# A series product placed behind the C product of its step, and a capped exponential placed one slot later

### Which function is being tuned?

```python
for i in range(nl):
...
    xc = _silu(xc)
    dbc = jnp.einsum('bld,ed->ble', xc, W_x[i])
    delta, Bm, Cm = jnp.split(dbc, [rk, rk + n], axis=-1)
    delta = jax.nn.softplus(jnp.einsum('blr,dr->bld', delta, W_dt[i]) + b_dt[i])
    A = -jnp.exp(A_log[i])
    deltaA = jnp.exp(delta[..., None] * A)
    BX = (delta * xc)[..., None] * Bm[:, :, None, :]
    _, hs = jax.lax.associative_scan(combine, (deltaA, BX), axis=1)
    y = jnp.einsum('bldn,bln->bld', hs, Cm) + D[i] * xc
    out = jnp.einsum('bld,ed->ble', y * _silu(z), W_out[i])
    x = x + out
```

### Which lines change?

In GpSimd's list the series product of the first half moves from slot 19 to slot 20. In slot 19 it stood ahead of the C product of step 9; in slot 20 it stands behind it, and ahead of `linear`. In ScalarE's list the Relu and Exp that make the capped exponential of the second half move from slot 19 to slot 20, so the half decay of slot 19 now comes before them. Those of the first half stay in slot 16.

```diff
@@ GpSimd, start_of @@
-                if w in (19, 26):
+                if w in (20, 26):
                     series(j, w // 26)
                 if w in (20, 28):
                     linear(j, w // 28)
@@ ScalarE, start_of @@
                     if w == 19 + 5 * hf:
                         own.wait(of[j, hf, 1])
                         act.activation(t2, t2, ACT.Relu, bias=n_ln0[:, 0:1]).then_inc(d_lb, 1)
                         act.activation(u2, u2, ACT.Identity, bias=sq_c[:, 0:1]).then_inc(d_w, 1)
-                    if w == 16 + 3 * hf:
+                    if w == 16 + 4 * hf:
                         act.wait_ge(sh_ev, turn(i, f"dt{2 * hf + 1}") + 1)
                         if i >= 0:
                             act.wait_ge(st_du, 16 * (2 * i + hf + 1))
                         own.link(act.activation(ts2, t2, ACT.Relu, bias=nl64[:, 0:1]))
                         capped[j, hf] = own.mark(act.activation(ts2, ts2, ACT.Exp, scale=-1.0, bias=nl64[:, 0:1]))
```

### What did one profiled run look like?

The page is one execution under the profiler, slowest core; times in us unless marked ns, Lnnn a source line. Parts: engine busy times, 40 slices in busy tenths (PEclk is TensorE's granted clock), DMA queues, the critical chain, the costliest instruction groups (busy, mean ns, idle before and its releaser), DMA issues.

```text
span 4235.8 us, 49656 instructions
## 1 busy us (share of the span) xinstructions
PE 3346.9 (79%) x16576; PEld 1679.1 (40%) x16584; DVE 2953.0 (70%) x3490; ACT 2392.5 (56%) x4561; POOL 2310.8 (55%) x1015
## 2 busy tenths in 40 slices
PE   7979989889869997576777777777777775698796
PEld 3444444444459996222222222222222221345453
DVE  3575557556641112599998999999999999575757
ACT  3465455545622222777777777777777774162443
POOL 2354345435520003488988888888988888250130
PEclk9999999999979998788888889888888886799998
DMA  6000000000068885565655566556555556000000
GB/s 238 21 6 11 21 16 2 21 16 11 1 250 314 316 319 189 117 147 133 144 129 126 135 144 153 131 137 151 134 137 132 130 129 179 33 7 15 11 1 10
DMA packets 153397, 457.15 MB, mean 108 GB/s; under 512 B 19056, under 2 KB 65008, under 8 KB 131024
## 3 DMA queue, kind: packets, MB, share of 16 engines
q1 hardware_dynamic: 148224, 440.81, 37.8%
q0 software_dynamic: 4944, 13.51, 0.9%
HBM read 371.54 MB, written 82.71 MB: 107 GB/s over the span
## 4 chain that ended last, share of the span: by engine, by line
PE 28%; issue 23%; POOL 21%; DVE 16%; ACT 10%; SPq 2%; DMA 1%; POOLq 0%; DVEq 0%; ACTq 0%
POOL AR L769 11%; DVE AR L2188 7%; PE PS L1551 6%; POOL AR L882 5%; DVE PS L2181 3%; PE PS L1561 3%; PE PS L1611 3%; PE PS L1351 3%; ACT AR L1204 3%; PE PS L1359 2%; PE PS L1392 2%; PE PS L1379 2%; PE PS L1675 1%; POOL AR L839 1%; PE PS L1649 1%
## 5 line engine op out<-in xcount | busy, mean ns | idle before, releaser
L882 POOL TENSOR_TENSOR AR<-AR 128x2048 f32<-128x2048 f32 x256 | 1160.4, 4533 | 144.7 <-DVE AR L2188 144.7
L2188 DVE TENSOR_TENSOR_SCAN AR<-AR,PS 128x2048 f32<-128x2048 f32 x256 | 1131.2, 4419 | 44.5 <-ACT AR L1204 37.4
L769 POOL TENSOR_TENSOR AR<-AR,rden 128x1024 f32<-128x1024 f32 x320 | 603.0, 1893 | 874.9 <-DVE rden L1901 807.9
L1204 ACT ACTIVATE AR<-AR,mcol 128x511 f32<-128x511 f32 x1024 | 673.2, 709 | 1.8
L2181 DVE TENSOR_TENSOR PS<-AR,PS 128x2048 f32<-128x2048 f32 x256 | 587.7, 2296 | 108.9 <-PE PS L1661 57.9
L1675 PE MATMUL PS<-AR,upper 128*32 128x512 f32 x2048 | 335.8, 733 | 265.2 <-POOL AR L882 264.1
L1392 PE MATMUL PS<-ident,AR 128*128 128x128 f32 x2560 | 350.4, 280 | 88.5 <-POOL AR L769 54.1
L1392 PEld LDWEIGHTS PS<-ident,AR 128*128 128x128 f32 x2560 | 276.7, 142 | 317.1 <-POOL AR L769 200.8
L957 ACT ACTIVATE AR<-PS 128x512 f32<-128x512 f32 x320 | 189.7, 593 | 264.6 <-PE PS L1392 263.5
L1579 PE MATMUL PS<-AR 128*128 128x512 f32 x512 | 284.3, 685 | 45.5 <-ACT AR L1118 26.5
L1379 PE MATMUL PS<-AR 32*128 32x512 f32 (+1 forms) x1280 | 295.3, 653 | 20.9 <-ACT e L950 10.9
(11 more groups left out here) (284 smaller groups left out, 5090.7 us busy)
## 6 DMA issues: line engine op xcount, KB each, us to landing
AR<-in_xw SPq DMA_DIRECT2D x39, 3072.0 KB, 10.4
AR<-mid_dl SPq DMA_DIRECT2D x256, 256.0 KB, 5.4
AR<-mid_du SPq DMA_DIRECT2D x256, 256.0 KB, 6.3
AR<-mid_cs SPq DMA_DIRECT2D x256, 256.0 KB, 3.0
mid_xs<-AR SPq DMA_DIRECT2D x32, 512.0 KB, 7.8
mid_cs<-AR SPq DMA_DIRECT2D x16, 1024.0 KB, 12.8
mid_dl<-AR SPq DMA_DIRECT2D x32, 512.0 KB, 2.8
mid_du<-AR SPq DMA_DIRECT2D x32, 512.0 KB, 4.9
```

The source lines that it names most:

```text
L769: pool.tensor_tensor(probs[:, i % 4], probs[:, i % 4], rden[:, i % 4, :].rearrange("p (q o) -> p q o", o=1).to_broadcast([P, 2, 512]), ALU ...
L882: pool.tensor_tensor(m_H[:, D % 3], m_H[:, D % 3], m_cb[:, D % 2:D % 2 + 1, :].to_broadcast([P, 4, 512]), ALU.mult).then_inc(d_hc, 1)
L1204: ins = act.activation(m_H[:, D % 3, g, 1:512], m_dlr[:, G % 2, g, 1:512], ACT.Exp, scale=mcol[:, i // B, at:at + 1])
L2188: v.tensor_tensor_scan(H, H, PS[:, 2:6, :].rearrange("p g s -> p (g s)"), 0.0, ALU.mult, ALU.add).then_inc(d_scan, 1)
```

### How long did it take before?

| what | value |
|---|---|
| median of 3 runs | 4236.67 us (4235.01 to 4237.41) |
| the profiled execution's own time | 4237.43 us |
| its span | 4235.8 us |
| PE busy | 3346.9 us, 79% |
| DVE busy | 2953.0 us, 70% |
| ACT busy | 2392.5 us, 56% |
| POOL busy | 2310.8 us, 55% |
| C products (L882) | 256, from 1761.3 to 3624.8 us, 4533 ns mean |
| scans (L2188) | 256, 4419 ns mean |
| B products (L2181) | 256, 2296 ns mean |

### Did it help?

The edit saved 0.75% of the run time.

| | before | after |
|---|---|---|
| median, us | 4236.15 (4235.01 to 4237.41) | 4206.04 (4204.82 to 4208.08) |
| ratio, 95% interval | 1 | 0.9925 [0.9911, 0.9939] |
| span of the profiled execution, us | 4235.8 | 4206.4 |
| start of the first scan to start of the last, us | 1863.5 | 1828.4 |
| start of the last scan to the end of the span, us | 615.5 | 620.7 |

A forecast was written before the change was run, and what follows sets the result against it. The prediction took VectorE to set the pace in the state-space stage, interrupted by waits for spread and decays. About 50 plus 20 us removed, less 8 given back, made 4237 - 62 = 4175 us, range 4145 to 4212.

The forecast's parts named there:

- VectorE sets the pace, and what interrupts it is waiting for the spread and the decays: State-space stage: VectorE's product and scan run back to back, interrupted by 57.9 us of spread and 37.4 us of decay waits.
- The C product of step 9 fills GpSimd's idle time: GpSimd, step 9: the C product would run from 2295.4 to 2299.9, inside the old idle time, instead of starting at 2302.78.
- The C product of step 10 comes 4.4 us earlier: GpSimd, step 10: the C product would start near 2305.2 instead of 2309.58, the 4.4 us persisting until the backlog clears.
- About 50 of the 57.9 us of spread wait go: VectorE's waits ahead of its product for TensorE's spread: those following slot 19, about 50 us, would go.
- About 20 of the 37.4 us of decay wait go: VectorE's waits ahead of the scan for ScalarE's decays: about 20 us would go; those ahead of the late C product stay.
- Some 8 us are given back at residual waits: Deduction from the 70 us gain: some 8 us return at residual waits, leaving 62 us.
- ScalarE's capped exponential counts nothing: ScalarE: the capped exponential moves behind one half decay; both halves ran near its old place, so no gain was counted.
- The strongest way to the other side, an uncovered 2.35 us in each pass for 4272 us,: A later Identity on ScalarE costs 2.35 us in each of 15 passes, 35 us; slower by over 0.2% had chance 0.05.
- the decay term: The forecast's part for VectorE's waits for ScalarE's decays ahead of the scan: about 20 of 37.4 us gained.

### Why was the prediction right on the direction and the main mechanism, wrong on the decay waits, and too high on the gain?

The main cause of the measured gain is GpSimd's order alone. (A pass has 16 steps, 0 to 15; the change is at step 9 of 15 of the 16 passes. In each step VectorE multiplies and scans, GpSimd makes the C product, and TensorE sums it.) With only the series product moved behind the C product of step 9, the kernel took 4203.5 us against 4236.2; with only ScalarE's capped exponential moved, it took 4240.3 us, a ratio of 1.0007 [0.9997, 1.0017]. In the kernel before, GpSimd stood idle 5.2 us a pass ahead of the series product, waiting for ScalarE, with a finished scan ready to be worked on. VectorE then waited for TensorE's spread at step 12, 51.0 us over 15 passes. With the series product moved that wait is 0.

Point by point:

- *VectorE sets the pace, and what interrupts it is waiting for the spread and the decays.* Right. Both are in the lists of waits, 57.9 and 37.4 us before and 16.8 and 47.9 us after, while the busy times of VectorE stayed at 2953 us.
- *The C product of step 9 fills GpSimd's idle time.* Right, but not from the end of its scan. The prediction had it start at once; it starts 2.4 us (median) behind the scan's end, most of it (28.8 us in 15 passes) because its own data are not there. The load of C stands behind four loads of mid_du, the stored product of delta and x, in SyncE's list. Before the change this load landed unseen behind a GpSimd that was later still.
- *The C product of step 10 comes 4.4 us earlier.* Mis-sized: it came 2.7 us earlier in one pass, counted from the start of the scan of step 9. In the median over the passes it fell from 6.7 to 3.5 us behind its own scan. The prediction had the advance persist for the next steps, and it did: the C products of steps 11 and 12 are 3.4 us late as well. This rest of the backlog is what holds up step 13.
- *About 50 of the 57.9 us of spread wait go.* Mis-sized: 41.1 went. All 51.0 us at step 12 went, but 12.4 us came up at step 13.
- *About 20 of the 37.4 us of decay wait go.* This is the step that failed. The decay wait rose by 10.5 us, nearly all of it at step 13 (7.6 to 19.3 us). The prediction kept only decay waits ahead of the late C product and counted the later ones as gone; the next wait stood one step behind, on the same chain.
- *Some 8 us are given back at residual waits.* Mis-sized: 24.1 us came back at step 13, the 12.4 us of spread and 11.7 us of decay that the two points above already hold. Outside the sum, VectorE's wait for TensorE's output product fell from 42.7 to 36.8 us (5.0 of it in the passes), and the block behind the passes took 5.2 us longer in the profiled execution.
- *ScalarE's capped exponential counts nothing.* Right: the whole change took 4206.0 us and the series product alone 4203.5 us, with ratios to the kernel before of 0.9925 [0.9911, 0.9939] and 0.9921 [0.9905, 0.9938]. The capped exponential alone had the 1.0007 given above.
- *The strongest way to the other side, an uncovered 2.35 us in each pass for 4272 us,* did not come about: with the series product in its new place ScalarE's Identity, the last activation that the series product needs, was done in time in nearly all passes (two waits are left, 21.5 us in all over the whole span, where 17 waits took 98.9 us before).

The sum that was forecast was 50 + 20 - 8 = 62 us. Measured in the lists of waits it is 41.1 - 10.5 + 5.0 = 35.6 us, beside 35.1 us by which the passes got shorter, less 5.2 us behind them. The time of 4206.0 us lies in the range of 4145 to 4212, near its upper end. That it does is owed to the width of the range, not to the decay term, which had the wrong sign.

Where the rest of the expected gain went was shown with three runs on top of the change. With the four loads of mid_du issued behind the load of C for step 9, the kernel took 4190.0 us, and the spread wait at step 13 fell from 14.3 to 0.7 us. In the pass looked at, that load had been issued 4.5 us after its buffer was free, because SyncE was still issuing the four, and was then in flight for 6.7 us; with the new order it was issued at once. With the linear product cut to 64 of 512 columns (0.47 instead of 2.36 us), so that the C product of step 10 came 1.8 us earlier, it took 4167.0 us, and both waits at step 13 went from 33.6 to 1.9 us. With half of one gate projection left out on TensorE, GpSimd being as late as in the changed kernel, it took 4190.5 us, with 21.3 us of waits at step 13 (the kernel before took 4240.8 us beside that run). So the lost half lay at step 13, on a chain of GpSimd's C product of step 10, then TensorE's sum, direct term and gate projection, then the spread on one side and ScalarE's decay on the other.

TensorE's clock took part in it. Over the 5.3 us behind the C product of step 10 the granted clock had a mean of 0.94 in the kernel before and 0.59 in the changed one, between the full 2.4 GHz and the half of it, 1.2 GHz. The page "TensorE: Matmul & The Clock Gate" of the Trainium skill, in its Part 1 on the clock gate, has it that the throttled clock is the default and activity releases it. The changed kernel's low clock comes right behind a pause of 2.9 to 4.2 us in which TensorE waits for GpSimd, which agrees. In the kernel before, the long pause of 8.9 to 9.9 us lies one step earlier, and the one right ahead is 0.6 to 1.8 us; that its clock is full in most passes agrees too.

The kernel before shows by itself that the clock matters here. Its C product of step 10 starts 6.7 us behind its scan in all 15 passes. In 12 of them the granted clock behind it is 1.00, and VectorE waits 0.17 to 0.34 us for the decay of step 13 and not at all for the spread. In the other three the clock is 0.68, and VectorE waits 1.28 or 1.29 us for the decay and 0.58 to 0.64 us for the spread. Here is one window of either kind (us, PE, PEld, DVE, ACT, POOL busy, clock, DMA share, GB/s), and the scans of step 13 of the same two passes:

```profile
2314.10:2319.40 5.30, 5.25 (x14) 1.57 (x14) 5.08 (x2) 4.13 (x7) 5.30 (x2) 0.68 0.45 148
2666.90:2672.20 5.30, 4.17 (x18) 1.31 (x18) 5.17 (x2) 5.30 (x9) 5.30 (x2) 1.00 0.41 148
```

```profile
2323.68 4.42 DVE L2188 TENSOR_TENSOR_SCAN AR<-AR,PS 128x2048 f32<-128x2048 f32 x1 [1.29 <-ACT AR L1204]
...
2675.85 4.42 DVE L2188 TENSOR_TENSOR_SCAN AR<-AR,PS 128x2048 f32<-128x2048 f32 x1 [0.34 <-ACT AR L1204]
```

The same holds between two of the runs. With the four loads of mid_du issued later the C product of step 10 is 2.3 us behind its scan in all 15 passes, at a clock of 0.50 to 0.65, and the decay wait is 0.55 to 1.29 us. With the small linear product five passes have it 2.1 to 2.4 us behind, at 1.00, and there is no wait. Lateness counts as well: with the small linear product, two passes at 0.68 whose C product was only 0.9 and 1.6 us behind did not wait either. No run changed the clock and nothing else, so how much of the 11.7 us of added decay wait is the clock's and how much the lateness's is not settled.

Not settled either is what sets the block behind the passes to 615 or 621 us. It took 614.7 to 615.5 us in four profiled executions and 620.6 to 620.8 us in three, and ScalarE's move alone, which changed nothing in the passes, fell among the latter. The times of single executions of one kernel differ by as much (4198.0 and 4203.0 us with the series product alone). TensorE's clock does not explain it plainly: over the 100 us from 200 us behind the last scan on, it is 0.98 in the kernel before and 0.95 in the changed one, but over the first 100 us it is 0.84 and 0.86.

### What carries over to other kernels?

When an engine works through a fixed list, put the product that waits for another engine behind the work whose input is already there; here one line moved gave 33 us of 4236. To size such a gain, do not only add up the waits that follow: remove the first, advance everything by what it gives, and look for the next release on the same chain, which here returned 24.1 of 51.0 us one step later. Look too at what was late without being seen, such as a load whose reader used to be later still, and at what the engine that issues it does just before.

### What did the runs show of the hardware that was not expected?

- A load can pay twice behind others. SyncE needed 10.6 us to issue four loads of mid_du of 256 KB each, two of them 4.4 and 4.5 us, so that the load of C for step 9, 256 KB, was issued 4.5 us after its buffer was free in the pass looked at. It was then in flight 6.7 us, with the DMA engines 0.99 busy, against a median of 3.0 us. With the four loads issued behind it instead, it was issued within 0.04 us, and GpSimd's wait of 28.8 us for it was gone. The Trainium skill's page "DMA: Bandwidth & Descriptors", section "Queues, rings and completion order", states that each DMA engine takes the descriptors of a ring in their order; this pair of runs agrees, though it does not tell that order from a shared bandwidth.
- Taking a wait away can lower the clock of unchanged work behind it. The mean granted clock over the 5.3 us behind the C product of step 10 went from 0.94 to 0.59 when GpSimd's idle time ahead of the series product was gone. On TensorE the wait ahead of the sum of step 9 got shorter, but the one right ahead of the sum of step 10 got longer, from 0.6 to 1.8 us before to 2.9 to 4.2 us after. The eight matmuls of a sum took 1.07 us at full clock in one pass of the kernel before, and 1.63 us in the same pass of the changed one:

```profile
2660.13 1.94 PE L1675 MATMUL PS<-AR,upper 128*32 128x512 f32 x8 [9.15 <-POOL AR L882]
2661.99 3.78 PE L1579 MATMUL PS<-AR 128*128 128x512 f32 x4
2665.70 0.47 PE L1661 MATMUL PS<-AR,sel 64*32 64x512 bf16 x4
2666.92 1.07 PE L1675 MATMUL PS<-AR,upper 128*32 128x512 f32 x8 [0.74 <-POOL AR L882]
```

```profile
2637.38 1.94 PE L1675 MATMUL PS<-AR,upper 128*32 128x512 f32 x8 [3.74 <-POOL AR L882]
2639.24 3.78 PE L1579 MATMUL PS<-AR 128*128 128x512 f32 x4
2642.96 0.61 PE L1661 MATMUL PS<-AR,sel 64*32 64x512 bf16 x4
2646.50 1.63 PE L1675 MATMUL PS<-AR,upper 128*32 128x512 f32 x8 [2.93 <-POOL AR L882]
```

In the first of the two, TensorE had almost no pause between the late sum of step 9 and that of step 10; in the second it paused 2.93 us, and the direct term that follows takes 2.08 us where it took 1.12 us.
